# Moving the context transposes ahead of the probability transposes in a two-attention decoder layer

**Profile.** How to read it: one execution, slowest core, us unless ns; L and a number is a source line. 1 busy time by engine, 2 the same in 40 slices (tenths; PEclk the granted TensorE clock), 3 DMA queues, 4 the chain that set the end, 5 groups by cost and what they waited for, 6 DMA issues and landing times. The chain is left out here.

```text
span 810.1 us, 33669 instructions
## 1 busy us (share of the span) xinstructions
PE 702.5 (87%) x13537; PEld 525.0 (65%) x13537; DVE 643.9 (79%) x1669; ACT 521.3 (64%) x1037; POOL 539.2 (67%) x534
## 2 busy tenths in 40 slices
PE   7868999999998888988999999976899889989980
PEld 3556676676676666666667666754466566779870
DVE  6868898898998878989999998886699789437650
ACT  4655787787787776777778787862465347526540
POOL 5837787887887887787888888842100047737773
PEclk9989999999999999999999999995999999989995
DMA  8951000000000100000000013000000013356520
GB/s 226 311 131 33 2 0 0 0 0 0 0 0 3 30 20 18 17 15 17 26 16 15 15 28 106 2 2 2 0 1 1 1 55 128 119 158 175 160 86 15
DMA packets 46982, 39.17 MB, mean 48 GB/s; under 512 B 12507, under 2 KB 42661, under 8 KB 46909
## 3 DMA queue, kind: packets, MB, share of 16 engines
q1 hardware_dynamic: 42812, 28.69, 13.2%
q0 software_dynamic: 4096, 9.50, 3.4%
HBM read 20.22 MB, written 18.46 MB: 48 GB/s over the span
## 5 line engine op out<-in xcount | busy, mean ns | idle before, releaser
L900 POOL TENSOR_TENSOR logit<-logit,top 128x1024 f32<-128x1024 f32 x128 | 243.7, 1904 | 38.1 <-DVE top L744 37.9
L623 ACT ACTIVATE probT<-probT_ps 128x512 f32<-128x512 f32 x256 | 139.3, 595 | 90.2 <-PE probT_ps L465 89.3
L744 DVE TENSOR_REDUCE top<-logit 128x16 f32<-128x1024 f32 x128 | 156.0, 1219 | 3.3
L465 PE MATMUL probT_ps<-cst,logit 128*128 128x128 f32 x1024 | 141.5, 282 | 10.6 <-ACT logit L618 9.5
L465 PEld LDWEIGHTS probT_ps<-cst,logit 128*128 128x128 f32 x1024 | 112.8, 143 | 44.4 <-issue 35.6
L618 ACT ACTIVATE logit<-logit 128x1024 f32<-128x1024 f32 x128 | 135.8, 1061 | 0.9 <-POOL logit L900 0.9
L478 PEld LDWEIGHTS out_ps<-v_bd,probT 128*32 128x32 f32 x8192 | 83.8, 111 | 62.8 <-issue 46.0
L478 PE MATMUL out_ps<-v_bd,probT 128*32 128x18 f32 x8192 | 97.3, 187 | 19.8 <-ACT probT L623 8.2
L1148 POOL DMA_INDIRECT slots<-record,place_i x48 | 46.7, 974 | 89.2 <-DVE record L1467 77.0
L870 POOL TENSOR_SCALAR k_bd<-k_sb,cst 128x512 f32<-128x512 f32 x128 | 86.3, 693 | 2.6 <-issue 1.1
L452 PE MATMUL score_ps<-k_bd,q_sb 32*64 32x256 f32 x2048 | 76.5, 392 | 11.4 <-issue 7.3
(11 more groups left out here) (218 smaller groups left out, 1204.9 us busy)
## 6 DMA issues: line engine op xcount, KB each, us to landing
slots<-empty SPq DMA_DIRECT2D x1, 7224.0 KB, 33.3
dense_y<-slots SPq DMA_DIRECT2D x56, 129.0 KB, 2.5
ctx_in<-in_ctx SPq DMA_DIRECT2D x16, 256.0 KB, 2.8
w<-in_L_ffn_W SPq DMA_DIRECT2D x16, 128.0 KB, 2.6
out<-x_all SPq DMA_DIRECT2D x4, 256.0 KB, 2.9
out<-dense_y POOLq DMA_INDIRECT x56, 2.7
cst<-in_cst SPq DMA_DIRECT2D x1, 852.0 KB, 6.8
slots<-record,place_i POOLq DMA_INDIRECT x48, 2.6
```

Source lines behind the costliest of these rows:

```text
L465: mm = pe.transpose(probT_ps[:, m, :], logit[2 * w + t][:, 2 * m:2 * m + 2, :], ident)
L623: act.activation(probT[t][:, 4 * half:4 * half + 4, :], probT_ps[:, 4 * half:4 * half + 4, :], ACT.Copy).then_inc(s_pTe, 1)
L744: dve.tensor_reduce(top[2 * w + t][:, :], logit[2 * w + t][:, :, :], AX.X, ALU.max).then_inc(s_top, 1)
L900: pool.tensor_tensor(logit[2 * w + t][:, :, :], logit[2 * w + t][:, :, :], top[2 * w + t][:, :].unsqueeze(2).to_broadcast([P, HEADS, SEQ]) ...
```

**Starting point.**

| what | value |
|---|---|
| median of 3 runs | 809.47 us (808.07 to 811.16) |
| the profiled execution, its own time | 812.02 us |
| its span in the profile | 810.1 us |
| TensorE (PE) busy | 702.5 us (87%) |
| VectorE (DVE) busy | 643.9 us (79%) |
| GpSimd (POOL) busy | 539.2 us (67%) |
| ScalarE (ACT) busy | 521.3 us (64%) |

**Task.**

```python
x = x + _L0_attn_ref(_layernorm(x), ...)                      # causal, distance decay
x = x + _L0_xattn_ref(ctx_1024, _layernorm(x), mask, ...)     # q from x, k and v from ctx_1024
x = x + _L0_ffn_ref(_layernorm(x), Wg, W1, W2)                # 8 experts, one per token

# in _L0_xattn_ref (kv is ctx_1024, q the normalised x):
query = (q_cat @ Wq + bq).reshape(B, S, H, D)
key_ = (kv_cat @ Wk + bk).reshape(B, S, H, D)
value = (kv_cat @ Wv + bv).reshape(B, S, H, D)
logits = (jnp.einsum('bqhd,bkhd->bhqk', query, key_) + bias[None, None]) / jnp.sqrt(D)
weights = jax.nn.softmax(jnp.where(mask, logits, jnp.finfo(dt).min), axis=-1)
attn = jnp.einsum('bhqk,bkhd->bqhd', weights, value).reshape(B, S, F)
return attn @ Wo + bo
```

**Change tried.** On TensorE the context transposes are issued right behind the scores and ahead of the transposes of the probabilities. On ScalarE the copy of the transposed context is issued right behind the exponential and ahead of the copies of the transposed probabilities. No instruction is added or taken away, and all buffers and semaphores stay as they are.

```diff
@@ TensorE
                         scores(n + 1, 1, b, par)
                     elif near is not None:
                         scores(n + 1, 0, b + 1, 1 - par)
+                    if h == 1 and far:
+                        transpose_ctx(b + 2, par)
                     transpose_probs(n, h, 0)
                     if started:
                         transpose_out(n - 1)
-                    if h == 1 and far:
-                        transpose_ctx(b + 2, par)
@@ ScalarE
                     if h == 1 and far is not None:
                         evacuate_x(b + 2)
                     exponential(n, h, 0)
+                    if h == 1 and far:
+                        evacuate_ctx(b + 2)
                     evacuate_probs(n, 0)
                     if started:
                         evacuate_out(n - 1)
-                    if h == 1 and far:
-                        evacuate_ctx(b + 2)
```

**After the run.** The edit saved 0.73% of the run time.

The changed kernel takes 804.81 us (median of 7 runs, 802.32 to 808.19) against 810.19 us for the kernel before in the same set (7 runs, 808.07 to 812.42): ratio 0.9927, 95% interval 0.9908 to 0.9946, so 5.4 us faster, and 4.4 to 7.5 us by the interval. The profiled execution of each is a single one: its span is 806.2 us after and 810.1 us before, 3.9 us apart, at mean granted clocks of 0.961 and 0.962.

A forecast was written before the change was run, and what follows sets the result against it. VectorE was taken as nearly full (36.90 of 40 us), its 4.7 us of waits for the output projection bounding the gain. Counting 3 us, 809.5 less 3 is 806.5 us; it predicted 806.8 us, range 803.5 to 811.0.

The forecast's parts named there:

- a time within 0.5%: Whole kernel: time within 0.5% of the kernel before, chance 0.57, against 0.30 for faster and 0.13 for slower.
- The rival that gave 803 us: Cross-attention: TensorE the limit in most blocks, so half of the 13.6 us is gained; no separate chance given.
- the 16 holds: Cross-attention: TensorE idles 0.85 us before projecting the next queries, some 13.6 us in all, little of it on the path.
- The bound by VectorE's waits: Residual addition on VectorE: gain bounded by its waits for the output projection, 4.7 us in all, 3 us counted.
- the waits for the values: VectorE in the cross-attention: 12.0 us over 28 steps, starting behind the residual addition and mostly staying.
- the later exponential: ScalarE in cross blocks: next exponential perhaps 0.2 us later, taking back 0.2 us of the gain in some blocks.

The follow-up runs named there:

- the lighter kernel before: Kernel before, with row statistics reading 8 of 128 columns in the cross-attention and final statistics: 807.77 us, ratio to the kernel before 0.9972.
- the lighter changed one: Changed kernel, with row statistics reading 8 of 128 columns in the cross-attention and final statistics: 802.44 us, ratio to the kernel before 0.9916.

**Why the prediction was right.**

The forecast was 806.8 us with a range of 803.5 to 811.0, from 809.5 us; the changed kernel took 804.81 us beside 810.19 us for the kernel before, ratio 0.9927 (0.9908 to 0.9946). Direction and range held; the gain was 5.4 us where about 3 us were forecast, and a time within 0.5%, which I called likeliest, was not what came (it was 0.73%). The rival that gave 803 us, with TensorE the limit in most blocks, is as close to the measured time as the forecast is.

**The main cause** is that TensorE no longer waits for the copy of the context ahead of the query and output projections. In the kernel before it was held 0.85 to 0.94 us there, at all 16 copies of the context; with the copy moved up the hold is gone. Two runs show that this is the cause. With the output projection put ahead of the query projection and the context left last on both engines, the kernel took 804.12 us: all of the gain with no context moved. With TensorE's new order kept and only ScalarE's copy of the context put back to its old place, it took 815.29 us beside 809.86 us for the kernel before: the new order of TensorE alone is a loss of 5.4 us.

**The hold removed, and what it is worth.** The prediction said that little of the 16 holds, 13.6 us in all, lies on the path. That held: from the first to the last of the 16 copies of the context, 15 blocks, the profiled executions are 4.4 us apart (251.5 and 247.1 us). Below, the first five of these blocks are the ones in code that runs for the first time, and the ten later ones are repeated passes of one loop. From the start of the scores to TensorE's next transposes of probabilities the kernel before took 5.06 us and the changed one 4.67 us in the later blocks, so 0.39 us of 0.85. Two things take the rest: the context transposes ahead of the probabilities delay what ScalarE copies behind them (0.44 us by themselves, as the run with the old copy order shows, if nothing hides them), and then the next exponential is the floor, for which TensorE now waits 0.30 us. The kernel with the output projection first reaches the same 4.67 us.

**The bound by VectorE's waits.** The prediction bounded the gain by VectorE's waits for the output projection, 4.7 us between 280 and 515 us, and counted 3 us of them. They fell by 3.1 us in that stretch, and the waits for the values stayed (12.0 and 11.8 us), as forecast. But the measured gain of 5.4 us is above the bound (its interval is 4.4 to 7.5 us). The window was one reason: it leaves out the first moved copy, at 263.2 us, and from 255 us on these waits were 5.7 us and are 1.9 us. Stretch by stretch the bound follows the gain. The rows are VectorE's waits for the output projection in the first five blocks and then in the ten later ones of the kernel before, and in the ten later ones of the changed kernel; in its first five there is none:

```profile
DVE x_all L757 <- PE out_ps L493: 3.0, 4, 0.8
...
DVE x_all L757 <- PE out_ps L493: 2.4, 6, 0.8
...
DVE x_all L757 <- PE out_ps L493: 1.6, 5, 0.8
```

So 3.0 us of waits went where 3.4 us were gained, and 0.8 us where 1.0 us were gained.

**The term that was mis-sized** is what the later exponential was to take back, 0.2 us in some blocks. It started 3.46 us behind the scores before and after: ScalarE does the same work in another order, and in the blocks shown it was idle 1.17 us ahead of the probabilities' copy then and 1.18 us ahead of the context's copy now. So nothing was taken back.

**Where the gain lies.** The prediction treated the blocks as one. The first five gave 3.4 us (87.7 to 84.3 us) and the ten behind them 1.0 us (163.8 to 162.8 us). In the later ones VectorE stands in the way: TensorE, now early, waits for its residual addition ahead of the values in seven of the ten blocks, which it never did in the kernel before. Blocks of about 16.6 and of about 16.2 us alternate there. In the long ones TensorE waits 0.56 or 0.57 us and nothing is gained; in the short ones it waits 0.16 or 0.17 us and about 0.1 us is gained. The row of the changed kernel:

```profile
PE out_ps L478 <- DVE x_all L757: 2.4, 7, 0.6
```

With lighter statistics on VectorE the change was worth 2.8 us in the same ten blocks, in single traces; the timed difference of those two kernels was 5.3 us, uncertain by about 2 us.

In the first five the time from the scores to the next transposes of probabilities fell by 0.5 us at the first three copies and by 0.39 us at the next, about 2.3 us in all five, an estimate. TensorE is behind there, with issue gaps of its own. These are its waits there with no releaser, in the kernel before and then in the changed one:

```profile
PE out_ps L478 <- issue: 4.4, 4, 1.4
...
PE front_ps L412 <- issue: 0.9, 1, 0.9
PE score_ps L452 <- issue: 0.6, 1, 0.6
```

```profile
PE out_ps L478 <- issue: 2.6, 5, 0.8
...
PE score_ps L452 <- issue: 1.2, 2, 0.6
```

They sum to 5.9 and 3.8 us, but the 0.9 us ahead of the query projection (L412) is the hold itself: it ends 0.1 us behind the copy of the context, as the other holds do.

```profile
263.20 0.62 ACT L576 ACTIVATE cT<-front_ps 128x512 f32<-128x512 f32 x1
...
263.92 0.67 PE L412 MATMUL front_ps<-xT,w_in 128*128 128x512 f32 x1 [0.90 <-issue]
```

That leaves 5.0 us of gaps before and 3.8 us after, 1.2 us less, which covers the rest of the 3.4 us. The hold counted out in the same way, the gaps were 5.3 us in the lighter kernel before, which has TensorE's old program too, and 3.9, 3.6 and 3.0 us in the three other kernels whose TensorE program was changed: the one with the old copy order (3.9), where the hold is still there, the one with the output projection first and the lighter changed one. So about 1 us of the gain in the first five blocks may belong to TensorE's rearranged program and not to the hold. Each kernel was traced once, and no run separates the two. In these five blocks of the kernel before the queue that loads instructions moved 15 packets, and in the time from the sixth copy to 515 us one:

```profile
q8 instruction: 15, 0.25, 1.1%
```

```profile
q8 instruction: 1, 0.02, 0.0%
```

The Trainium skill, Runtime: NRT & Kernel Launch, Instruction fetch mechanics, says that the instruction memory is refilled in blocks of 16 KiB; 0.25 MB in 15 packets agrees with that. It adds that the cost of crossing from one block to the next is mostly hidden. In these five blocks code was being loaded while TensorE showed gaps of up to 1.4 us, and in the ten later ones, with one packet, its gaps come to 0.8 us, 0.2 us at most each; that loading causes them is not shown.

The profiled spans differ by 3.9 us and the timed medians by 5.4 us. In the profiles the scores ahead of the first moved copy start at 260.22 us before and 260.75 us after, 0.5 us later, then 4.4 us are gained, and behind the scores ahead of the last copy 298.4 us pass in both. The other 1 us of the medians is no larger than what single executions scatter by, 4 to 6 us: of the seven of the changed kernel the fastest (802.32 us) had a mean granted clock of 0.975 and the slowest (808.19 us, the profiled one) 0.961. The clock was full (1.00) from 80 to 515 us in both profiles and lower in stretches outside, which the change does not touch.

**What to carry to other kernels.**

When an in-order engine is held by a copy at the end of another engine's step, ask what stands behind the hold: here the piece that a nearly full VectorE needed (the output projection) was ready and waited behind one that was not (the query projection), and swapping those two gave as much as moving the copy. A transpose and its copy belong together: moved alone to the front, the transpose only delayed the others and cost 5.4 us. Count a removed hold by how far the next shared point comes forward (0.39 of 0.85 us), not by its length, and look at code that runs for the first time apart from the repeated passes of a loop. The Trainium skill, Perfetto Trace Analysis, Optimization Strategy, says that the most-contended engine can change between regimes of one kernel. This trace agrees in part: VectorE was busy 83% of the first five blocks (73.1 of 87.7 us) and 91% of the ten later ones (148.8 of 163.8 us), and in the changed kernel TensorE waits for it 7 times in the later ones and never in the first five; but TensorE's own share, which is modelled, stays the larger, 87% and 92%.

**What the hardware showed that I had not expected.**

- ScalarE's copy of the same 128x512 tile took 616 ns behind the copy of the attention output and 597 ns behind the exponential, in all 16 instances of each kernel. In the second place ScalarE was also idle for over 1 us just before it, in the first not at all, so which of the two shortens the copy stays open.
- Cutting the row statistics from 128 to 8 of the columns took four of them from 0.86 to 0.37 or 0.43 us, yet the kernel before gained only 2.1 us by it: VectorE's waits for the output projection from 255 to 515 us grew from 5.7 to 13.2 us. An engine 92% busy in a window is not by that the only limit.
